# A decoder layer with 8-bit style fake quantisation on eight cores: bias rows added in quarters, gate and up begun in other PSUM banks, and SyncE's queue reordered at two stage borders

## The diff under test

GpSimd adds the bias row in four instructions of 512 columns, and VectorE waits for each quarter instead of the whole row. The steps of gate and up take `pV` first and then the two halves of `pS`, so that the first step waits for the row of scales alone, and the second and third for the first two and the last two of the last tile's bank additions; the down projection's order of banks turns with it. On SyncE's queue the transpose of weight row tile 1 goes ahead of the transposes of x tiles 14 and 15 and ahead of the loads of weight row tiles 2 to 5; of those loads two are left there, the others and the first load of the down weights (2816 KB) come later, among the first three steps of gate and up. At the down projection `load_slab(1)` and `load_slab(2)` (2816 KB each) go ahead of a load of h and ahead of the six loads of x2.

```diff
--- before.py
+++ after.py
@@ -279,8 +279,8 @@
     MAGIC = 12582912.0
     NEV = NT * NOB
     banks, pMh = m.banks, m.pMh
-    pGU = [m.pS[0], m.pS[1], m.pV]
-    pY = [banks[b] for b in (4, 5, 0, 1, 2, 3)]
+    pGU = [m.pV, m.pS[0], m.pS[1]]
+    pY = [banks[b] for b in (2, 3, 4, 5, 0, 1)]
     hblk = [4, 5, 6, 7, 0, 1, 2, 3]
 
 
@@ -654,12 +654,13 @@
                 e.wait_ge(p_wo, 4 * (tt + 1))
                 load_at(tt + 2)
             if tt == NT - 1:
-                e.wait_ge(p_wo, 4 * NT)
-                for r in (2, 3, 4, 5):
-                    load_w1(r)
-                load_w2(0)
+                turn_w1(1)
             if tt:
                 turn_x(tt - 1)
+            if tt == NT - 1:
+                e.wait_ge(p_wo, 4 * NT)
+                load_w1(2)
+                load_w1(3)
             e.wait_ge(a_x2, tt + 1)
             e.dma_start(out=m.x2_d[tt * 128:(tt + 1) * 128, :],
                         in_=m.x2b[:]).then_inc(st_x2, 16)
@@ -676,8 +677,6 @@
                 load_w1(1)
             if tt == 11:
                 turn_w1(0)
-            if tt == 15:
-                turn_w1(1)
 
 
         def store_h(s):
@@ -719,12 +718,15 @@
             ee = s - (NST - 8)
             if s == 0:
                 turn_x(NT - 1)
-                load_w1(6)
+                load_w1(4)
+                load_w1(5)
             elif s == 1:
                 turn_w1(2)
-                load_w1(7)
+                load_w1(6)
+                load_w2(0)
             elif s == 2:
                 turn_w1(3)
+                load_w1(7)
             elif s >= 4 and p < L - 1:
                 if k == 0:
                     load_w1(2 * p + 6)
@@ -756,11 +758,11 @@
                     e.wait_ge(st_h[q % 4], 16 * (q // 4 + 1))
                 load_h(0)
                 load_h(1)
-            if ee >= 4:
-                load_h(ee - 4 + 2)
             if ee == 7:
                 e.wait_ge(p_gu, NST)
                 load_slab(1)
+            if ee >= 4:
+                load_h(ee - 4 + 2)
         store_h(NST - 1)
         load_h(6)
         load_h(7)
@@ -779,10 +781,10 @@
                                    ob * 512:(ob + 1) * 512]).then_inc(
                             ld_x2[i % 6], 16)
 
+        load_slab(2)
         e.wait_ge(st_x2, 16 * NT)
         for i in range(6):
             load_x2(i)
-        load_slab(2)
         load_h(8)
         load_h(9)
         qn = 8
@@ -1097,8 +1099,9 @@
                     if s >= 3:
                         e.wait_ge(v_h, s - 2)
                     elif s == 0:
-                        e.wait_ge(v_y, 4 * NT)
                         e.wait_ge(v_xr, 3)
+                    else:
+                        e.wait_ge(v_y, 4 * NT - 4 + 2 * s)
                     if p == 0:
                         e.wait_ge(tr_x[0], 32 * (k + 1))
                         e.wait_ge(tr_x[1], 32 * (k + 1))
@@ -1435,8 +1438,7 @@
             for ob in range(NOB):
                 yb = y[:, ob * 512:(ob + 1) * 512]
                 e.wait_ge(p_wo, 4 * tt + ob + 1)
-                if ob == 0:
-                    e.wait_ge(g_xt, tt + 1)
+                e.wait_ge(g_xt, 4 * tt + ob + 1)
                 e.tensor_tensor(yb, banks[ob], yb, ALU.add).then_inc(v_y, 1)
                 e.wait_ge(v_y, 4 * tt + ob + 1)
                 e.bn_stats(m.bst[:, ob * 6:(ob + 1) * 6], yb).then_inc(
@@ -1931,8 +1933,10 @@
         e.wait_ge(ld_bo, 16)
         for tt in range(NT):
             e.wait_ge(ld_xt[tt % 2], 16 * (tt // 2 + 1))
-            e.tensor_tensor(m.xt[tt % 2][:], m.xt[tt % 2][:], m.bob[:],
-                            ALU.add).then_inc(g_xt, 1)
+            for ob in range(NOB):
+                yb = m.xt[tt % 2][:, ob * 512:(ob + 1) * 512]
+                e.tensor_tensor(yb, yb, m.bob[:, ob * 512:(ob + 1) * 512],
+                                ALU.add).then_inc(g_xt, 1)
         e.wait_ge(a_x2, NT)
         e.memset(m.hmax[:], 0.0).then_inc(g_hz, 1)
```

## What the kernel has to compute

```python
def _L0_attn_ref(x, wq, bq, wk, bk, wv, bv, wo, bo):      # 16 heads, 4 kv heads, D = 128
    q = (x @ wq.T + bq).reshape(B, T, H, D)               # k, v likewise; then rotary on q, k
    scores = jnp.einsum('btkgd,bskd->bkgts', qg, k) * scale
    scores = scores + jnp.tril(jnp.ones((T, T)))[None, None, None]
    out = jnp.einsum('bkgts,bskd->btkgd', softmax(scores), v).reshape(B, T, C)
    return out @ wo.T + bo
...
def _L0_ffn_ref(x, w_gate_up, w_down):                    # _ste: round to 127 steps per row
    gate_up = jnp.einsum('bsh,oh->bso', _ste(x), _ste(w_gate_up))
    h = silu(gate_up[..., :I]) * gate_up[..., I:]
    return jnp.einsum('bsi,oi->bso', _ste(h), _ste(w_down))

x = layernorm(x + attn(x))       # x is (4, 4096, 2048) float32
x = layernorm(x + ffn(x))        # I = 5632
```

## Where the time went without the edit

| | before |
|---|---|
| time, median of 3 (us) | 3603.16 (3600.6 to 3603.17) |
| profiled execution: its time / span of its slowest core, core 0 (us) | 3608.17 / 3606.5 |
| spans of the eight cores (us) | 3568.7 to 3606.5 |
| TensorE busy | 3460.9 us, 96% of the span |
| VectorE / ScalarE / GpSimd busy | 64% / 48% / 4% |
| mean granted TensorE clock, core 0 | 0.988 |

### Its profile

How to read it: one execution, slowest core, us unless ns; L and a number is a source line. 1 busy time by engine, 2 the same in 40 slices (tenths; PEclk the granted TensorE clock), 3 DMA queues, 4 the chain that set the end, 5 groups by cost and what they waited for, 6 DMA issues and landing times.

```text
span 3606.5 us, 50168 instructions; the slowest of 8 cores (3568.7 to 3606.5 us)
## 1 busy us (share of the span) xinstructions
PE 3460.9 (96%) x15832; PEld 1557.8 (43%) x16096; DVE 2297.4 (64%) x2913; ACT 1747.9 (48%) x1644; POOL 144.3 (4%) x93
## 2 busy tenths in 40 slices
PE   6999999999999999997799999999999999999998
PEld 2444444444444443443344444444444444444444
DVE  2336888888888887787456656566566554526352
ACT  2008999999999999222334334334334321001010
POOL 0220000000000000222000000000000000000000
PEclk8999999999999999999899999999999999999999
DMA  8511232211111113667799897998898658678783
GB/s 257 170 59 33 59 74 59 51 36 39 36 39 36 36 34 129 169 167 189 217 232 242 222 256 202 260 233 237 222 264 211 177 171 287 233 264 275 247 286 118
DMA packets 514974, 588.64 MB, mean 163 GB/s; under 512 B 353696, under 2 KB 452384, under 8 KB 485792
## 3 DMA queue, kind: packets, MB, share of 16 engines
q1 hardware_dynamic: 509728, 560.25, 54.2%
q0 software_dynamic: 4992, 25.17, 4.1%
HBM read 430.02 MB, written 111.28 MB: 150 GB/s over the span
## 4 chain that ended last, share of the span: by engine, by line
PE 71%; DVE 8%; DMA 8%; SPq 4%; issue 4%; ACT 3%; POOL 1%; DVEq 0%; ACTq 0%; POOLq 0%
PE pS L1106 16%; PE pV L987 12%; PE pS L968 11%; PE pS L1140 8%; PE pV L1106 8%; PE pM L887 6%; PE pV L1140 4%; SPq L619 2%; DMA wT<-wqi 2%; PE pS L863 2%; PE pS L848 2%; DMA xt<-x_own 1%; DMA slab<-w2T_d 1%; DMA hraw<-h_d 1%; DVE hraw L1568 1%
## 5 line engine op out<-in xcount | busy, mean ns | idle before, releaser
L1744 ACT ACTIVATE pring<-pS,betaM 128x1024 bf16<-128x1024 f32 x1024 | 1097.0, 1114 | 87.9 <-PE pS L968 76.9
L1106 PE MATMUL pS<-xqT,wT 128*128 128x512 bf16 x3703 | 826.6, 380 | 50.8 <-DMA wT<-wqi 37.9
L968 PE MATMUL pS<-qh,k_fm 128*128 128x512 bf16 x1994 | 597.9, 379 | 7.1 <-ACT pring L1744 2.4
L987 PE MATMUL pV<-pring,v_tm 128*128 128x512 bf16 x2012 | 595.3, 379 | 9.8 <-DVE pvraw L1312 7.6
L1106 PEld LDWEIGHTS pS<-xqT,wT 128*128 128x128 bf16 x3776 | 369.6, 98 | 498.1 <-issue 58.8
L1106 PE MATMUL pV<-xqT,wT 128*128 128x512 bf16 x1816 | 408.1, 379 | 5.1 <-DMA wT<-wqi 3.0
L1140 PE MATMUL pS<-slab,hq 128*128 128x512 bf16 x1848 | 404.5, 380 | 4.3 <-DMA slab<-w2T_d 4.3
L887 PE MATMUL pM<-xo,wq 128*128 128x512 bf16 x1007 | 376.5, 380 | 3.1 <-DMA wq<-wqb 1.9
L1368 DVE TENSOR_TENSOR tree<-pring 128x2048 bf16<-128x2048 bf16 x256 | 312.2, 1220 | 34.3 <-ACT pring L1744 22.5
L987 PEld LDWEIGHTS pV<-pring,v_tm 128*128 128x128 bf16 x2048 | 198.1, 98 | 252.9 <-issue 22.4
L968 PEld LDWEIGHTS pS<-qh,k_fm 128*128 128x128 bf16 x2048 | 194.9, 97 | 259.1 <-issue 120.6
(11 more groups left out here) (118 smaller groups left out, 2670.9 us busy)
## 6 DMA issues: line engine op xcount, KB each, us to landing
wraw<-w SPq DMA_DIRECT2D x88, 1024.0 KB, 6.4
slab<-w2T_d SPq DMA_DIRECT2D x128, 704.0 KB, 10.9
w2raw<-w SPq DMA_DIRECT2D x16, 2816.0 KB, 12.5
h_d<-hst SPq DMA_DIRECT2D x176, 256.0 KB, 5.1
hraw<-h_d SPq DMA_DIRECT2D x32, 1408.0 KB, 9.5
stg<-xb SPq DMA_DIRECT2D x32, 1024.0 KB, 6.2
w2T_d<-w2Ts SPq DMA_DIRECT2D x16, 1408.0 KB, 8.2
wq<-wqb POOLq DMA_DIRECT2D x32, 512.0 KB, 5.4
```

The lines of the kernel that those rows point to most:

```text
L968: i = e.matmul(m.pS[k % 2][:, th * 512:(th + 1) * 512], key, m.qh[n % 2][:, th * 512:(th + 1) * 512], start=True, stop=True)
L987: i = e.matmul(m.pV[:, th * 512:(th + 1) * 512], val, m.pring[:, sl + th * 512:sl + (th + 1) * 512], start=(j == 0), stop=(j == NS - 1))
L1106: i = e.matmul(pGU[s % 3][:, gu * 512:(gu + 1) * 512], m.wT[p % 2][gu][:, c * 128:(c + 1) * 128], m.xqT[:, c * T + k * 512: c * T + (k + 1 ...
L1744: e.activation(m.pring[:, (k % 12) * TG:(k % 12 + 1) * TG], m.pS[k % 2][:], AF.Exp, bias=m.betaM[n % 2][:, kb:kb + 1], scale=1.0).then_inc ...
```

## On the chip

Change in run time: -1.0%.

The changed kernel takes 3568.3 us in its undisturbed executions (3567.33 and 3569.25). Against the kernel before, the ratio of the undisturbed executions is 0.990, with a 95% interval of 0.9883 to 0.9917: 36 us faster (30 to 42).

A forecast was written before the change was run, and what follows sets the result against it. TensorE, busy 96% of the span, was taken to bound the kernel, with gains only where it idles: 9 + 24 + 5 = 38 us gives 3565 us, put at 3568 for new waits, range 3553 to 3584.

The forecast's parts named there:

- bias in quarters: Output projection: adding the bias row in quarters wins 9 us of the 14.3 us TensorE waits for VectorE's additions.
- begin of gate and up: Start of gate and up: waits of 32.6 us together go, 9 us come back, 24 us net gained.
- 7.57 us for the PSUM banks: Start of gate and up: using unused banks takes away TensorE's 7.57 us wait for the banks.
- 25.05 us for the up weights: Start of gate and up: the early transpose takes away TensorE's 25.05 us wait for transposed up weights.
- 9 us that come back as new waits: Gate and up, fourth and fifth steps: waits for the row of scales and weight tiles 2 and 3 return 9 us.
- slabs of the down projection: Down projection: second slab leaves about 7 us earlier, removing a 7.26 us wait; loads of h become tight, 5 us gained.
- VectorE's layer norm and the next tile's load remain in the loop: Output projection: these still limit the loop, so only 9 of the 14.3 us wait are counted as gain.
- The strongest way to the other side: Late weight transposes and h loads behind slabs stall TensorE over 40 us, ending near 3612 us; chance of slower 0.03.

## Looking back

### Why the prediction was right, and where its terms were not

The forecast was 3568 us, by three terms of 9 us (bias in quarters), 24 us (begin of gate and up: 7.57 us for the PSUM banks and 25.05 us for the up weights, less 9 us that come back as new waits) and 5 us (slabs of the down projection), 38 in sum, of which 3 were taken off again. Measured: 3568.3 us, ratio 0.990 (0.9883 to 0.9917). The direction and two of the three places were right; at the third, the slabs, no gain is shown. That the total agrees so closely is luck: the first term was too small and the second too large, by amounts that nearly cancel.

**The quarters gave 21.6 us instead of 9.** With the bias row added in quarters and nothing else changed, the kernel took 0.994 (0.992 to 0.996) of before. The forecast counted 9 us of the 14.3 us that TensorE waited for VectorE in the output projection, because "VectorE's layer norm and the next tile's load remain in the loop". That step failed: with the quarters alone those waits fell to between 0 and 1.5 us on every core, and the wait for the banks, counted in another term, from 7.57 to 1.33 us. One reason lies in the layer norm itself, which the forecast took at its usual length. In the kernel before, VectorE's normalisation of one row tile (1.35 us) was held back whenever it began behind GpSimd's 4.5 us addition to the other tile. In VectorE's timeline and GpSimd's, core 0 before:

```profile
1639.28 5.52 DVE L1462 TENSOR_SCALAR xt<-xt,lnst 128x2048 f32<-128x2048 f32 x1
```

```profile
1639.21 4.50 POOL L1934 TENSOR_TENSOR xt<-xt,bob 128x2048 f32<-128x2048 f32 x1 [7.42 <-DMA xt<-x_own]
```

GpSimd began 0.07 us earlier and ended at 1643.71; the normalisation ended at 1644.80, 1.1 us after it. So it is with all 18 normalisations of that trace that took longer than 1.35 us: each ended 1.1 us after a GpSimd addition that had begun up to 2.06 us before it (in one case 0.07 us after). In the 35 other overlaps the normalisation began first and took its 1.35 us, and GpSimd's addition became up to 5.63 us long. In the same trace the 16 normalisations take, on core 0 and on core 6:

```profile
L1462 DVE TENSOR_SCALAR xt<-xt,lnst 128x2048 f32<-128x2048 f32 x16 | 40.2, 2511 | 2.1 <-DVE lnst L1460 0.5
```

```profile
L1462 DVE TENSOR_SCALAR xt<-xt,lnst 128x2048 f32<-128x2048 f32 x16 | 21.5, 1346 | 2.1 <-DVE lnst L1460 0.5
```

The five cores with 29.7 to 40.2 us there are those where TensorE waited 7.3 to 14.3 us for VectorE in that stage; the three with 21.5 us waited 0.3 to 2.5 us. But the stage became shorter on those three cores too, from 231.4 to 236.9 us before to 223.0 to 223.2 after, so the hold is not the whole gain. After the change the 16 normalisations take 21.5 to 22.5 us on all eight cores, here on core 2:

```profile
L1464 DVE TENSOR_SCALAR xt<-xt,lnst 128x2048 f32<-128x2048 f32 x16 | 22.3, 1393 | 1.7
```

With GpSimd in quarters but VectorE still waiting for the last of them, 13.7 us (8 to 19) were gained, though VectorE waited for the bias row as long as before (25.9 to 29.1 us): that is the shorter hold, which the forecast did not have. The earlier start, which it had, brought the output projection with the wait for banks down by another 13 us (237.8 to 224.6 us, medians of the eight cores); shortening the instructions alone had taken off 7 (from 244.9). How the 21.6 us divide between the two stays open. The Trainium skill, page "SBUF — State Buffer", section "Who interferes with whom", says that tensor_scalar can enter a mode in which VectorE uses the ports that it shares with GpSimd, and that whichever of the two issues first then has them for its whole instruction while the other is blocked. The 5.52 us and the 5.63 us agree; that it is the ports, no run here shows.

**A wait costs more than its idle time.** The forecast counted idle microseconds. On core 0 the output projection with the wait for banks shrank by 30.1 us (253.9 to 223.8 us), but the waits in it only by 23.8 (14.3 + 2.6 + 7.6 before, 0.7 after). The other 6 us are matmuls that ran slower: right behind the waits of 2.58, 4.48 and 3.47 us the granted clock was at 1.2 GHz, the lower of its two levels, for 3.4 us each, though not behind one of 3.33 us. The page has the matmuls before at 385 ns in the mean and after (core 2) at 379 ns,

```profile
L1055 PE MATMUL pS<-wo_s,ati 128*128 128x512 bf16 x1003 | 220.7, 379 | 2.1 <-DVE xt L1442 1.0
```

226.9 us before against these 220.7. The granted clock of the stage was 0.97 of the 2.4 GHz level before and 1.00 after.

**The begin of gate and up gave about 16 to 18 us instead of 24, and the banks hardly any of it.** With new banks and queue order alone the kernel took 0.995 (0.9916 to 0.9984) of before: 18 us, with an interval of 6 to 30 that does not exclude 24. Where banks, queue order and slabs came on top of the quarters, the output projection and gate and up became 15.6 us shorter in the medians of the eight cores (224.6 to 223.1 and 1263.8 to 1249.7 us). Putting the old banks back into the full change left it at 0.9897 (0.9871 to 0.9922), the same. With the queue's order alone, one execution took 3585 us, 19 us under the kernel before, and gate and up were as short as in the full change. So what counts is the queue: the transpose of the up weights ahead of the loads and of the x transpose that stood 20.75 us. Whether the transpose moved forward or the loads put off does it, no run separates. The term was mis-sized by the 7.57 us for the banks, which the quarters take away by themselves: with them VectorE ends 1.33 us after TensorE, and what remains is absorbed by the waits at the fourth and fifth steps (2.64 and 4.47 us), which the forecast had named. Its 9 us for what comes back fit: with the quarters in place, waits of 1.33 and 24.76 us (its slowest core) were left to take away, and 15.6 us were gained.

**The slabs gave no measurable time instead of 5 us.** With their order alone the ratio was 0.9987 (0.9964 to 1.001). The 7.26 us wait went, but in the full change a wait of 3.6 to 4.3 us for a tile of h, loaded behind the slab, came, with slower matmuls after it as after the old wait. In the full change the first 35 us or so of the down projection, up to its second row transpose, are 2.4 us shorter in the median (37.7 to 35.3 us), and the stage as a whole is not (634.5 and 634.9 us): the profile after also shows slab waits of 2.7 and 3.3 us later in the stage on core 0, where before there were 4.3 and 1.5. Whether the slab order is worth 0 or 5 us stays open.

The main cause of the 36 us, then, is two changes: short GpSimd instructions that neither hold VectorE back nor are waited for to the end (21.6 us alone, 14 to 29), and a weight transpose that no longer stands behind loads in SyncE's queue (19 us in one execution with nothing else changed; 18 us, 6 to 30, together with the banks).

The strongest way to the other side, late transposes and loads of h that stall TensorE by over 40 us, appeared in kind (2.64, 4.47 and 3.69 us) and not in size.

### What to carry to other kernels

Before a wait is priced by its own length, look at the mean and the longest time of each instruction in the loop that feeds it: one that sometimes takes four times its usual time, as the normalisation did (5.52 against 1.35 us), may be held by another engine. Compare its start and end with that engine's. Where GpSimd holds VectorE so, cut its work into short pieces, and put a small transfer that an engine needs soon ahead of large loads on the same queue. Count the two ends of a border together: taking away a wait whose engine stands at the next one a few microseconds later gains only the difference.

### What was not expected of the hardware

A VectorE tensor_scalar on 128x2048 float32 took 1.35 us alone and up to 5.65 us (core 1 before) when it started during a 4.5 us GpSimd tensor_tensor; with GpSimd's work in four pieces the longest on any core was 2.17 us after the change and 2.44 us in the two runs that changed the bias row alone. After a TensorE wait of 3.69 us the next 22 matmuls took 7.65 us instead of 4.91, so the wait cost 6.4 us; the granted clock was at the lower of its two levels, 1.2 GHz, from 2953.7 to 2960.6 us (core 0 after).

With five weight loads of 6912 KB in all ahead of it, a transpose of an x tile held SyncE's queue for 20.75 us (core 0 before, where the shortest of the 16 took 2.07 and the median 7.25 us); a transpose of a weight tile held it for 14.57 us behind 3840 KB and a store (core 2 after).
